# A Mamba, expert and ternary-FFN block on one core: last projection in the token layout, identity transposes ahead of the first matmuls, a table load and a release moved

### What does this kernel compute?

```python
x = x + attn(cond(x, condB_deltat, ...), ...)        # x: 32 sequences x 128 tokens x 128
x = x + ffn(cond2(x, itok_B_0_7, ...), ...)

# cond: pairs of rows rotated by frequency * delta_t, scaled by amplitude ** delta_t
# attn: layer norm, then a selective scan forward and one backward over the tokens
xi = silu(causal_conv(xz[..., :256]) + conv_b);  dt, B, C = split(xi @ x_proj_w.T)
delta = softplus(dt @ dt_proj_w.T + dt_proj_b);  A = -exp(A_log)          # 16 states
h = exp(delta * A) * h + (delta * xi) * B;  y = sum(h * C) + xi * D       # per token
y = (y * silu(z)) @ out_proj_w.T
out = glu(gelu(concat(y_f, y_r) @ dim_reduce_w.T + b)) + skip
# cond2: hidden = relu(x @ (wi + LoRA of the sequence's expert)); hidden @ (wo + LoRA)
def ffn(x):
    h = silu((x @ w1.T) * w1_s) * ((x @ w2.T) * w2_s)
    h = gelu((h @ h1.T) * h1_s)
    h = gelu((h @ h2.T) * h2_s)
    return (h @ w3.T) * w3_s                          # w3: 128 x 512, ternary
```

### What does the change do?

- The output scale `w3_s` is multiplied into the weights of `w3` once (`scale_w3`), from a row loaded to all partitions. `tok` multiplies each sequence's hidden values, as the stationary side, with these weights, and adds the transposed `x1T` in the same bank; the fill `w3` and its take on VectorE go.
- TensorE transposes the identity 48 times into `bank_y` as soon as the identity is there, before its timeline.
- For group 0 the exp/ln table is named at the take of `dbc0` rather than by the softplus after it. The exponential of `A_log` moves from the rotation tables into `norm_power`, and its negation behind `conv_weights`; ScalarE waits for it at the first decay.
- A take of `u` waits until the skip product of group g-2 has read it, no longer until y of g-2 was turned.
- Most slots of the tables have other values; the timeline begins at -80 instead of -48.

```diff
-FILL = {"norm": (-44.5, -25, -30, -27, -27, -26.5, -26),
+FILL = {"norm": (-42, -24.5, -32.5, -27, -26.5, -27, -27.5),
...
-        "w3": (71.5, 71.5, 71.5, 71, 70, 77.5, 83.5),
-        "tok": (73, 73, 72.5, 73.5, 71, 88.5, 95.5)}
-SETUP = {"fuse": -12.5, "wi0": -12.5, "wo0": 4.5, "wi1": -12, "wo1": 9.5, "wi2": 10, "wo2": 11, "wi3": 18.5,
...
+        "tok": (72.5, 72.5, 72.5, 70, 71.5, 96, 87)}
+SETUP = {"fuse": -12.5, "wi0": 1.5, "wo0": 4.5, "wi1": -35.5, "wo1": 10.5, "wi2": 11, "wo2": 13, "wi3": 17.5,
...
+MERGE_LAG, W3_AT = 2, 20.0
...
-SUM_LAG, HELD = 2, 3
+SUM_LAG, HELD, WARM_UP = 2, 3, 48
...
-FIRST, STEP, END = -48.0, 0.5, 96.0
+FIRST, STEP, END = -80.0, 0.5, 96.0
...
-BY_VECTOR = ("glu0", "res", "up0", "up1", "up2", "up3", "w3")
+BY_VECTOR = ("glu0", "res", "up0", "up1", "up2", "up3")
...
+        w3_scale = sb("w3_scale", [P, HID])
...
-                                 (h2_s[:, :, :], h2), (w3_s[:, :, :], w3)):
+                                 (h2_s[:, :, :], h2), (w3_s[:, :, :], w3),
+                                 (w3_scale[:, :], w3_row.to_broadcast([P, HID]))):
...
-                act.activation(a_neg[:, :, :].rearrange("p h n -> p (h n)"), col[:, COLS["a_log"]:COLS["a_log"] + HALVES * NST],
-                               ACT.Exp).then_inc(S.rot_act, 1)
                 use_table(SILU)
...
                 act.activation(neg_mean[:, :n], moments[:, :n, 0], ACT.Copy, scale=-1.0)
+                if g == 0:
+                    act.activation(a_neg[:, :, :].rearrange("p h n -> p (h n)"), col[:, COLS["a_log"]:COLS["a_log"] + HALVES * NST],
+                                   ACT.Exp).then_inc(S.a_made, 1)
...
                 if g >= 2:
 
-                    act.wait_ge(S.y_turned, 2 * (g - 2) + d + 1)
+                    act.wait_ge(S.skipped, 2 * (g - 2) + d + 1)
                     act.wait_ge(S.du_ready, 2 * (g - 2) + d + 1)
...
                 use_table(EXP_LN)
+                if u == 0:
+                    act.wait_ge(S.a_ready, 1)
...
                     return SILU
+                if g == 0 and name == "dbc0":
+                    return EXP_LN
...
             rotation_tables()
-            act.wait_ge(S.a_ready, 1)
...
+            def state_rates():
+                dve.wait_ge(S.a_made, 1)
                 dve.tensor_scalar(a_neg[:, :, :], a_neg[:, :, :], -1.0, A_LEAST, ALU.mult, ALU.min).then_inc(S.a_ready, 1)
...
-            def take_w3(g):
-                w = width(g)
-                x1T = rooms(g)[3]
-                wait_filled(dve, g, "w3")
-                dve.scalar_tensor_tensor(x1T[:, :w], bank(g, "w3"), c("w3_s"), x1T[:, :w],
-                                         ALU.mult, ALU.add).then_inc(taken_of(g, "w3"), 1)
+            def scale_w3():
+                dve.wait_ge(S.back_w_loaded, 7 * 16)
+                dve.tensor_tensor(w3_s[:, :, :], w3_s[:, :, :], w3_scale[:, :].unsqueeze(1).to_broadcast([P, FC, HID]), ALU.mult).then_inc(S.w3_scaled, 1)
...
-            def fill_w3(g):
-                hidB = rooms(g)[5]
+            def fill_tok(g):
+                x1T, hidB = rooms(g)[3], rooms(g)[5]
+                wait_taken(pe, g, "res")
+                wait(pe, S.w3_scaled, 1)
                 wait_hidden(pe, g, "h2_")
-                for q in range(FC):
-                    ins = pe.matmul(bank(g, "w3"), w3_s[:, q], hidB[:, q, :width(g)], start=(q == 0), stop=(q == FC - 1))
-                return ins
-
-            def fill_tok(g):
-                x1T = rooms(g)[3]
-                wait_taken(pe, g, "w3")
                 for s in range(sequences(g)):
-                    ins = pe.transpose(bank(g, "tok")[:, s * P:(s + 1) * P], x1T[:, s * LEN:(s + 1) * LEN], ident[:, :])
+                    at = slice(s * LEN, (s + 1) * LEN)
+                    for q in range(FC):
+                        pe.matmul(bank(g, "tok")[:, at], hidB[:, q, at], w3_s[:, q], start=(s == 0 and q == 0), stop=False, skip_group_check=True)
+                    ins = pe.matmul(bank(g, "tok")[:, at], x1T[:, at], ident[:, :], start=False, stop=True, is_transpose=True, skip_group_check=True)
                 return ins
...
+            pe.wait_ge(S.ident_ready, 1)
+            for i in range(WARM_UP):
+                pe.transpose(bank_y[:, i % HALVES, 0:P], ident[:, :], ident[:, :])
             for at, groups in timeline():
```

More of the change, by code:

```diff
@@ L37 @@
                   ("a_log", HALVES * NST), ("ln_g", 1), ("ln_b", 1), ("reduce_b", 1), ("glu_b", 2),
-                  ("w1_s", FC), ("w2_s", FC), ("h1_s", FC), ("h2_s", FC), ("w3_s", 1),
+                  ("w1_s", FC), ("w2_s", FC), ("h1_s", FC), ("h2_s", FC),
                   ("delta_t", BATCH // 2), ("freq", 1), ("amp", 1)):
@@ L50 @@
 AHEAD, AHEAD_LEAD = (8, 17), 5
-FILL = {"norm": (-44.5, -25, -30, -27, -27, -26.5, -26),
[12 rows of a table removed]
[L67 to L70, removed]
[22 rows of a table removed]
-        "tok": (73, 73, 72.5, 73.5, 71, 88.5, 95.5)}
-SETUP = {"fuse": -12.5, "wi0": -12.5, "wo0": 4.5, "wi1": -12, "wo1": 9.5, "wi2": 10, "wo2": 11, "wi3": 18.5,
-         "wo3": 18.5, "wi4": 20, "wo4": 19.5, "wi5": 22, "wo5": 24.5, "wi6": 25.5, "wo6": 27, "wi7": 30.5,
-         "wo7": 29}
@@ L97 @@
-MERGE_LAG = 2
-TAKE_LAG = {"norm": (30.5, -1, -46, -50, -56, 0.5, -64.5),
[12 rows of a table removed]
-            "out": (3.5, -68, 0.5, 2, 2, 2, 2),
[18 rows of a table removed]
[L132 to L142, removed]
@@ L143 @@
-DECAY_LEAD = 2
-VEC = {"gated": ((20.5, 20, 20, 21, 21.5, 19, 20.5), (34.5, 36, 36, 36, 36, 37, 38.5)),
[6 rows of a table removed]
[L153 to L160, removed]
+FILL = {"norm": (-42, -24.5, -32.5, -27, -26.5, -27, -27.5),
[12 rows of a table added]
+        "out": (36, 36, 38, 37, 37, 37, 39.5),
+        "glu1": (37.5, 38, 40, 39, 39, 39, 45.5),
+        "glu0": (39.5, 42, 41, 41.5, 41.5, 40.5, 46),
+        "res": (40.5, 43, 41.5, 41.5, 41.5, 40.5, 48),
[21 rows of a table added]
+        "tok": (72.5, 72.5, 72.5, 70, 71.5, 96, 87)}
@@ new lines @@
+SETUP = {"fuse": -12.5, "wi0": 1.5, "wo0": 4.5, "wi1": -35.5, "wo1": 10.5, "wi2": 11, "wo2": 13, "wi3": 17.5,
+         "wo3": 17.5, "wi4": 18, "wo4": 19.5, "wi5": 22.5, "wo5": 24.5, "wi6": 26, "wo6": 29, "wi7": 34,
+         "wo7": 32.5}
+MERGE_LAG, W3_AT = 2, 20.0
+TAKE_LAG = {"norm": (1, -1.5, -50, -197.5, -61, -95.5, -108.5),
[12 rows of a table added]
+            "out": (3.5, -65.5, 0, 2, 2, 3, 14.5),
[18 rows of a table added]
+            "tok": (-113.5, -74, -61, 2.5, -2.5, -76, -92.5)}
+ACT_AT = {"scale": (-58, -41.5, -41.5, -36, -36, -41.5, -36),
+          "normalise": (-47.5, -27.5, -32, -28, -28.5, -28.5, -29.5),
+          "softplus": ((-11.5, -5, -5, -6, -6, -6.5, -8), (7, 5.5, 1, 1.5, 1.5, 1, -1)),
+          "copied": ((19, 17.5, 19, 19, 18.5, 18, 19), (34, 35, 33, 32.5, 34.5, 32.5, 49.5)),
+          "front": (0, -12.5, -10.5, -10, -11, -11, -11.5),
+          "silu": (50.5, 51.5, 53.5, 52.5, 51, 53, 28),
+          "skip": ((12, 4, 5, 8.5, 9.5, 14.5, 10), (30.5, 4, 23.5, 28, 10, 30, 22.5)),
+          "sigmoid": (41, 43, 42, 40.5, 42, 43, 55.5),
+          "gelu": ((61.5, 62, 61.5, 62, 60, 78, 136), (72.5, 70, 70, 70.5, 71.5, 101.5, 78)),
+          "power": (-56, -29.5, -35, -29, -30.5, -32.5, -32.5)}
@@ new lines @@
+DECAY_LEAD = 2
+VEC = {"gated": ((20, 19, 20.5, 21, 20.5, 19, 20.5), (35.5, 36, 36, 36, 36, 37, 54.5)),
[5 rows of a table added]
+       "stats": (-71, -37, -38, -33, -33.5, -34, -34),
+       "aggr": (-34, -36, -37, -32.5, -33, -34, -33.5)}
+GPS = {"residual": (-34.5, -11, -8, -11.5, -12.5, -9, 43),
+       "delta": ((-27, -3.5, -4.5, -4.5, -5, -5, -7), (6.5, 7, 1.5, 9, 11, 2.5, -1)),
+       "inputs": ((-30.5, -3.5, -4.5, -4, -5, -4, -3.5), (10.5, 12.5, 10.5, 12, 11.5, 7, 2.5)),
+       "mix": (-39.5, -40, -38, -36, -36, -35.5, -36)}
@@ L161 @@
 BX_LEAD, WEIGH_LAG, WEIGH_AFTER = 3, 1, 0.5
-SUM_LAG, HELD = 2, 3
+SUM_LAG, HELD, WARM_UP = 2, 3, 48
 TURN = (19.0, 36.0)
[L168 to L171, removed]
+LOADS = {"x": (-89, -44.5, -51.5, -55.5, -49, -47, -65.5),
+         "bc_store": ((-34.5, -8, -8.5, -9, -7.5, -8, -10), (7, 4, -1, 2, 8, 1.5, -1)),
+         "selected": ((36.5, 13, 31.5, 34.5, 17, 17, 22), (38, 32, 37.5, 35.5, 20, 40, 29.5), (39.5, 35.5, 37.5, 36.5, 20.5, 41, 55.5), (58.5, 36.5, 40, 37.5, 40, 42, 65)),
+         "store": (74, 74, 75, 78.5, 75.5, 72.5, 86.5)}
@@ L227, in build @@
 def build(nc, x, expert_ids, columns, conv_rows, w_in, w_x, w_dt, w_out, w_reduce, w_glu,
-          wi, wo, factors, w1, w2, h1, h2, w3, merged, bc_store, out):
+          wi, wo, factors, w1, w2, h1, h2, w3, w3_row, merged, bc_store, out):
     PI = float(np.pi)
@@ L317, in build @@
         names = """small_loaded conv_loaded front_w_loaded fuse_w_loaded back_w_loaded factors_loaded0 factors_loaded1 base_loaded
-            ident_zero ident_ready padded cols_ready rot_act rot_dve rot_ready a_ready conv_ready
+            ident_zero ident_ready padded cols_ready rot_act rot_dve rot_ready a_made a_ready conv_ready
```

(33 more changed lines are left out.)

### What did one profiled run look like?

The page is one execution under the profiler, slowest core; times in us unless marked ns, Lnnn a source line. Parts: engine busy times, 40 slices in busy tenths (PEclk is TensorE's granted clock), DMA queues, the critical chain, the costliest instruction groups (busy, mean ns, idle before and its releaser), DMA issues.

```text
span 1005.1 us, 13837 instructions
## 1 busy us (share of the span) xinstructions
PE 913.3 (91%) x4368; PEld 596.3 (59%) x4368; DVE 901.2 (90%) x696; ACT 794.8 (79%) x1294; POOL 849.9 (85%) x427
## 2 busy tenths in 40 slices
PE   4798777879989999999989999999989998999998
PEld 3555455756755566555755666556756585557556
DVE  2898999999999999999999999999999999998700
ACT  6968866898789976998599977898689968888632
POOL 0697998899999998999989898999999999778300
PEclk9798889889999999999999999999999999999999
DMA  3866765546636755556545836566465666545100
GB/s 111 280 207 210 208 183 148 160 151 211 207 121 190 211 160 176 174 172 190 174 139 171 252 118 197 162 194 177 159 198 151 205 178 180 171 151 137 63 1 16
DMA packets 97671, 167.44 MB, mean 167 GB/s; under 512 B 9920, under 2 KB 33408, under 8 KB 97344
## 3 DMA queue, kind: packets, MB, share of 16 engines
q1 hardware_dynamic: 97600, 166.57, 55.0%
HBM read 159.19 MB, written 7.34 MB: 166 GB/s over the span
## 4 chain that ended last, share of the span: by engine, by line
PE 30%; DVE 29%; issue 19%; ACT 12%; POOL 8%; DMA 2%; DVEq 0%; POOLq 0%; ACTq 0%; SPq 0%
DVE bank_d L1025 21%; PE bank_y L1322 7%; PE bank_m L1151 5%; POOL state L637 4%; ACT L668 4%; DVE state L1023 4%; PE bank_m L1235 3%; PE bank_m L1228 3%; DVE state L1030 3%; ACT bank_d L796 3%; POOL state L642 2%; PE bank_m L1242 2%; DMA c_rows<-bc_store 1%; PE bank_m L1201 1%; PE bank_m L1217 1%
## 5 line engine op out<-in xcount | busy, mean ns | idle before, releaser
L637 POOL TENSOR_TENSOR state<-du,b_rows 128x1024 f32<-128x1024 f32 (+1 forms) x288 | 616.6, 2166 | 46.9 <-PE bank_y L1322 43.7
L1025 DVE TENSOR_TENSOR_SCAN bank_d<-bank_d,state 128x1024 f32<-128x1024 f32 (+1 forms) x225 | 460.9, 2048 | 15.3 <-ACT bank_d L796 14.5
L796 ACT ACTIVATE bank_d<-delta,a_neg 128x512 f32<-128x512 f32 (+1 forms) x540 | 323.1, 634 | 79.0 <-DVE state L1030 73.6
L1322 PEld LDWEIGHTS bank_y<-ident,state 128*128 128x128 f32 x2048 | 240.9, 145 | 80.9 <-issue 62.4
L1322 PE MATMUL bank_y<-ident,state 128*128 128x128 f32 x2048 | 264.3, 280 | 17.1 <-DVE gated L1041 12.2
L1030 DVE TENSOR_TENSOR state<-bank_d,c_rows 128x1024 f32<-128x1024 f32 (+1 forms) x225 | 248.2, 1103 | 6.4
L642 POOL TENSOR_TENSOR state<-state,c_rows 128x1024 f32<-128x1024 f32 (+1 forms) x63 | 133.5, 2119 | 12.2 <-DVE state L1023 11.4
L1151 PE MATMUL bank_m<-xnT,w_conv 128*128 128x508 f32 (+7 forms) x288 | 117.8, 556 | 2.1 <-DVE x1T L1050 1.0
L1235 PE MATMUL bank_m<-hidA,h_s 128*128 128x512 f32 (+1 forms) x256 | 110.7, 581 | 6.6 <-ACT hidA L868 6.4
L1228 PE MATMUL bank_m<-hidB,h_s 128*128 128x512 f32 (+1 forms) x256 | 107.4, 567 | 1.9 <-DVE hidB L1064 1.0
L1023 DVE TENSOR_TENSOR_SCAN state<-bank_d,state 128x1024 f32<-128x1024 f32 (+1 forms) x45 | 91.9, 2041 | 0.0
(11 more groups left out here) (149 smaller groups left out, 1020.1 us busy)
## 6 DMA issues: line engine op xcount, KB each, us to landing
b_rows<-bc_store SPq DMA_DIRECT2D x256, 256.0 KB, 5.0
c_rows<-bc_store SPq DMA_DIRECT2D x256, 256.0 KB, 4.7
wsel<-merged SPq DMA_DIRECT2D x32, 512.0 KB, 3.4
merged<-hidA SPq DMA_DIRECT2D x8, 512.0 KB, 3.1
h_s<-in_h SPq DMA_DIRECT2D x2, 1024.0 KB, 9.6
xin<-in_x SPq DMA_DIRECT2D x7, 256.0 KB, 4.1
out<-cT SPq DMA_DIRECT2D x7, 256.0 KB, 3.8
wsel<-in_factors SPq DMA_DIRECT2D x8, 160.0 KB, 3.4
```

The lines of the kernel that those rows point to most:

```text
L637: nc.gpsimd.tensor_tensor(split(unit_state(u)), du[:, d, :, :width(g)], per_half(b_rows, u), ALU.mult).then_inc(S.bx_ready, 1)
L796: ins = act.activation(split(unit_decay(u))[:, h], delta[:, d, h, :width(g)], ACT.Exp, scale=a_neg[:, h, n:n + 1])
L1025: dve.tensor_tensor_scan(decay, decay, drive, 0.0, ALU.mult, ALU.add).then_inc(S.scanned, 1)
L1322: ins = pe.matmul(bank_y[:, h, s * P:(s + 1) * P], split(unit_state(u))[:, h, s * LEN:(s + 1) * LEN], ident[:, :], start=(n == 0 and s == ...
```

### How fast was the old version?

| what | value |
| --- | --- |
| median of 3 runs | 1011.33 us (1011.26 to 1012.2) |
| profiled execution | 1006.92 us, span 1005.1 us |
| busy: PE, DVE, ACT, POOL | 913.3, 901.2, 794.8, 849.9 us |
| DVE busy, 900 to 920 us | 17.88 of 20 us |
| DVE busy, 950 to 960 us | 0.69 of 10 us, PE 9.84 |
| PE clock granted, 30 to 40 us | 0.59 |
| PE clock granted, 40 to 50 us | 0.73 |
| first scan starts | 30.88 us |
| table loads of ScalarE | 68, mean 1.283 us |

### What was expected?

The front was taken to run in series, VectorE to bound the middle and TensorE the tail. Gains of 4.2 + 4.3 + 0.7 = 9.2 us were to bring 1011.3 to 1002.0 us, range 996.5 to 1007.0.

### What happened to the run time?

The edit saved 0.8% of the run time.

| | before | after |
| --- | --- | --- |
| median | 1011.47 us (22 runs) | 1002.44 us (22 runs) |
| profiled execution, span | 1006.92 us, 1005.1 us | 1001.87 us, 1000.1 us |
| first scan, last scan start | 30.88 us, 946.03 us | 28.69 us, 941.40 us |
| PE, DVE, ACT, POOL busy | 913.3, 901.2, 794.8, 849.9 us | 918.5, 895.7, 795.3, 841.6 us |

The ratio is 0.992 (95% interval 0.9905 to 0.9936): 9.0 us less, where 9.2 were forecast. One of the 22 runs after took 2394.11 us, in a slow state, and is left out of the ratio; the others took 998.56 to 1006.69 us.

A forecast was written before the change was run, and what follows sets the result against it.

The forecast's parts named there:

- the moved slots are neutral: Middle: moved slots cost or gain nothing, as ScalarE and TensorE work there behind VectorE.
- The strongest way to the other side: Retimed takes or added TensorE work make VectorE wait 2 us more in eight groups: 1018 us; slower by over 0.2%: 0.07.
- The evictions taken from VectorE: Middle, groups 0 to 6: evictions with the scale leave VectorE, 5.05 us, less 0.76 for scaling the weights once: 4.3 us.
- the middle: Stretch from 100 to 920 us, VectorE taken as the bound with waits of only 9.3 us; 4.3 us gain claimed.
- The front: First group's matmuls, softplus and first scan in series: 2.96 us from the transposes and 1.28 from the table load, 4.2 us.
- The table load: Front: 1.28 us between relu and softplus goes, the load being issued a step earlier while ScalarE waits for matmuls.
- The identity transposes: Front: get TensorE past half speed before the first real work, first sixteen convolution matmuls 6.64 to 3.68 us, 2.96 us gained.
- The tail: End of the kernel, TensorE taken as the bound: about 0.6 us from the last group, no more than 0.2 before: 0.7 us.
- the group before: Tail, group ahead of the last: 32 matmuls take 4.04 us for 3.45, and 0.76 goes: gain no more than 0.2 us.
- The release of u: Middle: releasing u earlier is neutral, as ScalarE and TensorE work there behind VectorE.

### Why the prediction came out near and its steps did not

The main cause of the outcome: the moved slots. They take back the waits that the joined projection brings, and so decide whether the change gains or loses. With the whole change on the slots of before the kernel took 1016.5 us, for 1011.5 before; with the moved slots it took 1002.4, 14.1 us less. The projection in token layout, put alone on the old slots, made the kernel slower, 1018.6 us. What the new slots would give without the projection was not tried.

That the forecast of 9.2 us met the measured 9.0 is luck. Its terms were read from one trace of before, of a run of 1006.9 us, and taken off a median of 1011.3. Against that trace the span of the change is 5.1 us shorter: 2.2 us ahead of the first scan (4.2 forecast), 2.4 from the first scan to the last (4.3 forecast), 0.5 behind the last scan (0.7 forecast). The other 4 us are there because the traced run was a short one: 16 of the 22 runs of before took 1010 us or more. A repeated run of usual length, 1012.4 us, has in its trace one scan of 7.18 us for 2.52, in a stretch 3.7 us longer, and two short falls of TensorE's clock in a stretch 2.3 us longer.

- **That the moved slots are neutral was the step that failed.** The prediction took ScalarE and TensorE to work behind VectorE whatever their order. But the projection's matmuls had left a slot of their own for the fill right ahead of the gate's fill (the matmuls of `glu0`, whose result VectorE takes), where four transposes of 0.6 us had stood. With the whole change on the old slots VectorE waited 12.1 us in five groups for the gate's fill, up to 4.0 us at a time, and its idle time between the first and the last scan was 44.5 us. With the new slots the five waits are gone and it is 31.0, about what it was before the change (30.0 and 32.0 in two traces). Moving the joined projection alone did not do this. With its fill earlier and its take left, the whole change on the old slots took 1021.4 us: TensorE waited 9.2 us for the bank, VectorE's idle time stayed at 45.3 us, and one scan took 6.66 us beside GpSimd's products. With fill and take earlier it took 1037.3: ScalarE stood 25.0 us at the take, and VectorE waited 45.9 us for decays. With the new slots for group 3 and later alone the kernel took 1013.9, its later part as fast as in the change and its earlier part 15.0 us longer. The small sum of VectorE's waits before, 9.3 us, tells how well the old order fits the old fills, not what another fill would do to it.
- **The strongest way to the other side had the wait right and its cause the wrong way round.** The prediction had priced the danger, retimed takes and more TensorE work per group, at 2 us of VectorE's time in each of eight groups, 1018 us. VectorE's wait on longer TensorE work did come, but in five groups, 12.1 us, and on the slots of before; the retiming took it away. That the projection alone on the old slots took 1018.6 us, nearly the same number, is chance.
- **The evictions taken from VectorE, 4.3 us forecast in the middle, are real: 4.1 us.** Seven evictions are gone, 4.82 us, less one scaling of the weights, 0.68 us. Against the trace that the prediction was read from, VectorE's busy time from the first to the last scan fell by 3.5 us (887.4 to 883.9) and its idle time rose by 1.0. Against a repeated run of before, one of usual length, it fell by 7.7 us (from 891.6) and the idle time by 1.0. Most of what goes beyond the evictions there is the scans with both operands in SBUF, which no term of the sum held: they took 48.1 us in that run, 43.4 in the first trace and 42.3 after. In the repeated run one of them met two products of GpSimd and took 7.18 us; in the first trace the same scan took 2.52. Whether the change has a part in this stays open: on the old slots these scans took 42.2 to 47.3 us in five kernels with the projection in token layout. Whether the other short and long runs of before differ in the same way was not seen, as only two of them have a trace.
- **The front, 4.2 us forecast, gave 2.2 us at the first scan in the trace of the change, and more in two others.** Against the repeated run of before it gave 1.4. The table load left the chain as said, 1.28 us. The identity transposes were to bring the first sixteen convolution matmuls from 6.64 us to 3.68; in the change they took 5.37. The transposes ran faster from 6 us on (12 in the two us before, 21 in the two after), but they end at 9.01 us and the first work comes at 10.66 and 11.72 us; the granted clock fell to 0.50, 1.2 GHz, between 12 and 13 us, inside the convolution, and was back at 1.00 from 16 us. The Trainium skill, in "TensorE: Matmul & The Clock Gate", What's actually happening, says that the throttled state is the default and activity releases it. The trace agrees: the clock is back at 1.00 with the convolution running. But of six traces with the transposes four are like this, and in two the clock stayed at 1.00 and the matmuls took 3.68 us, as forecast; their first scans came at 27.38 and 27.23 us, 3.5 and 3.65 us ahead of the 30.88 of before. Five traces without the transposes show 5.40 to 6.74 us. So this step holds in some executions and fails in others; what decides between them was not shown. With the transposes and the early table taken out of the change the kernel took 1003.3 us, 0.9 longer, within the spread of its runs: by scan 48 the lead was gone. On the old slots a lead of 1.41 us lasted to the last scan.
- **The tail, 0.7 us forecast, gave 0.5, and not by the steps named.** From the last scan to the end it took 58.65 us after and 59.12 before. The last group saved its eviction and hand-overs as said: from the start of its projection to the take behind it, 2.27 us for 3.08. But the group before, forecast to gain up to 0.2 us, lost 0.9: a table load of 1.28 us came onto the chain, and the 5.1 us of lead at the last group's selected projection were 4.2 by its first hidden layer. The two cancel: with the projection alone on the old slots the tail took 59.09 us, and so it did with the whole change on them. The 0.5 us came with the moved slots.
- **The release of u is neutral, as said, as far as can be seen:** put back alone, the kernel took 1003.9 us, 1.5 longer, with intervals that overlap.

Two things stay open: whether the new slots would help the kernel before without the projection, which was not tried, and which rows of the tables are the ones needed.

### What carries over to other kernels?

When two steps of a pipeline are joined, price the slot as well as the work: the joined step stands where one of the two stood, and what queues behind it in that engine, or behind its bank, is late by the whole of the other. A fixed issue order that fits an old set of steps is part of the cost of a new set, so a restructuring should be judged with the order retimed (here 1016.5 us on the old order and 1002.4 on the new), and the new order also without the restructuring. Before a sum is drawn from one trace, see where its time lies among the runs of that kernel; and before one pair of traces is taken for the worth of a step, see what the other traces show of the same step.

### What did the runs show of the hardware that was not expected?

- A scan with both operands in SBUF and GpSimd's two-operand products held each other up, and which of them waited differed between runs of one kernel: 7.18 us for VectorE beside 4.70 for two products, or 2.52 beside 6.69, with the scan starting 0.3 us ahead of the products both times. The scans that read their decays from PSUM took 2.28 to 2.29 us on average in every trace. The scaling of the weights, also from SBUF alone, took 1.77 us on the old slots, where two products of GpSimd ran beside it, and 0.68 on the new, where none did. The Trainium skill, in the "GPSIMD Engine Reference", 1. Specifications, says that the two engines share SBUF interfaces, with contention for VectorE instructions that have two SBUF inputs; the traces agree.
- The same sixteen matmuls took 5.40 to 6.74 us in five traces without transposes ahead, and in six with them 5.37 us four times and 3.68 twice. In the four the transposes ended at 8.8 to 9.1 us, TensorE stood idle for 1.7 to 2.0 us, and its granted clock fell to half in the middle of the dense matmuls that followed. In the two the transposes ended at 9.9 us, TensorE stood idle for 0.8 and 1.0 us, and the clock stayed at 1.00 through the matmuls.
- The granted clock also fell in the middle of the kernel, in one run and not in another at the same place: after 2.0 us of idle TensorE the same 32 matmuls took 5.35 us where the clock fell to 0.50, or 3.69 us at 1.00. Two such falls left the mean clock of that run at 0.972, for 0.973 in the run without them.
